# An AdaLN/FFN megakernel on one core: two blocks become one, the experts' low parts all go to VectorE, and the projection weight is loaded at the end of layer 0

### What does this kernel compute?

```python
# layer 0
h  = einsum('bct,bcd->bdt', x, weights[subjects])          # 64x64 weights chosen per item
x1 = x + ((silu(h @ gate_w.T * gate_s) * (h @ up_w.T * up_s)) @ down_w.T) * down_s
# layer 1: attention over a paged cache, a window of 256 keys and the 64 new ones
q, k, v = x1 @ Wq.T, x1 @ Wk.T, x1 @ Wv.T
q, k = rope(rms(q)), rope(rms(k))                          # 8 query heads, 4 key groups of 64
y  = softmax(mask(q @ K.T / 16)) @ V @ Wo.T                # K, V: cached rows and new rows, by block table
# layer 1: two of eight experts per token
table[e] = W with sums of atoms * importance added at 4096 places (mask_idx), one 512x512 matrix per expert
out = x1 + sum over the two chosen experts of p_e * (y @ table[e].T)   # router: y @ gate_w.T, top 2
```

### What was edited?

- The two blocks become one: each engine's second part stands behind its first part, with no barrier between. Waits take the barrier's place: POOL waits for the stores of k and v before the first gathers of new rows, and for `wr` and the filled lists before it goes on; DVE waits for the stores of q and k/v; POOL waits for x1's stores before the routed tiles. POOL's constants move in front, behind the last group's conditioning product (`proj_ps`).
- POOL's subtraction is gone. `early_stage` holds all eight pieces, so SP doesn't wait for low parts to load pieces 4 to 7. The early low parts are made by DVE in 16 halves (`early_low`, 64 columns each): four behind the last `rotate`, two behind the first `qT_copy`, and one at the end of each even unit 0 to 18.
- The late experts' pieces follow, one in each even unit: low parts in units 20 to 50, high parts in units 18 to 48, through two stage buffers instead of four; SP waits for a low part and then loads the piece two further on, ahead of that pair's store of y and load of q.
- `wo` has a place of its own in the memory that held the projection's weights; SP loads it when PE has finished the last q, k, v product, ahead of the fourth tile's stores. The transposes of `wo` go to banks 4 to 7, `wr` to bank 0; `wr` is copied by ACT, and `turn_q(0)` comes behind the product for `wr`.
- Some tiles lie elsewhere in memory (`experts_hi[2]`, `y_sb`, `woT`, `ends`, `passed`).

The diff without the moved and re-indented lines, and without the memory map:

```diff
+        EHALF = EPIECE // 2
+        HALVES = 2 * EARLY * EPIECES
+        AHEAD = 6
+        def low_item(n):
+            return n // 2 - (HALVES - AHEAD)
 # SP, last group of layer 0
-                            sp.wait_ge(early_ready, piece - 3)
-                            load_piece(piece)
+                            sp.wait_ge(early_loaded[piece % 4], 16)
+                            load_early(piece)
                     for j in range(TPG):
+                        if last and j == TPG - 1:
+                            sp.wait_ge(qkv_ps, GROUPS * TPG)
+                            sp.dma_start(wo[:, :, :], ...).then_inc(wo_loaded, 16)
                         store_qkv(j)
-                for s in q_stored + kv_stored:
+                for s in q_stored:
                     sp.wait_ge(s, 16 * (GROUPS * TPG // 2) + 16)
 # SP, layer 1
-                sp.dma_start(wo[:, :, :], ...).then_inc(wo_loaded, 16)
                 load_q(0)
+                sp.wait_ge(qT_ps, 1)
+                load_q(1)
+                sp.wait_ge(wr_ps, 1)
                 for piece in range(STAGES):
                     load_piece(piece)
-                sp.wait_ge(qT_ps, 1)
-                load_q(1)
-                for piece in range(STAGES, LATE):
-                    sp.wait_ge(experts_ready, piece - STAGES + 1)
-                    load_piece(piece)
                 for p in range(PAIRS):
+                    for at in (0, 2):
+                        i = low_item(4 * p + at)
+                        if 0 <= i < LATE - STAGES:
+                            sp.wait_ge(experts_ready, i + 1)
+                            load_piece(i + STAGES)
                     if p >= 1:
                         store_y(p - 1)
 # PE
-                turn_q(0)
                 pe.wait_ge(woT_ready, KT)
+                pe.wait_ge(qkv_copied, GROUPS * TPG + 2)
...
                 mm.then_inc(wr_ps, 1)
+                turn_q(0)
 # ACT
+                    if piece == 0:
+                        act.wait_ge(qk_ready, GROUPS * TPG + 2)
+                    if piece == PIECES:
+                        act.wait_ge(early_ready, HALVES)
...
+                act.wait_ge(wr_ps, 1)
+                act.activation(wr[:, :, :], bk(0)[:, 0:KT * E]..., ACT.Copy).then_inc(wr_ready, 1)
...
-                    if p == 0:
-                        for piece in range(at * LATE // 4, (at + 1) * LATE // 4):
-                            high_part(piece)
-                        if at == 3:
-                            act.wait_ge(experts_ready, LATE)
+                    if at % 2 == 0 and 0 <= low_item(n) + 1 < LATE:
+                        high_part(low_item(n) + 1)
 # DVE
+                def early_low(half):
+                    piece = half // 2
+                    k, r = piece // EPIECES, half % (2 * EPIECES)
+                    dve.wait_ge(early_hi, piece + 1)
+                    at = slice(r * EHALF, (r + 1) * EHALF)
+                    dve.tensor_tensor(experts_lo[k][:, :, at],
+                                      early_stage[:, piece, half % 2 * EHALF:(half % 2 + 1) * EHALF, :].rearrange("p r e -> p e r"),
+                                      experts_hi[k][:, :, at].bitcast(F32), ALU.subtract).then_inc(early_ready, 1)
+                for half in range(4):
+                    early_low(half)
                 make_mask(0)
                 make_mask(1)
                 qT_copy(0)
-                dve.wait_ge(wr_ps, 1)
-                dve.tensor_copy(wr[:, :, :], ...).then_inc(wr_ready, 1)
+                for half in range(4, AHEAD):
+                    early_low(half)
+                for s in q_stored + kv_stored:
+                    dve.wait_ge(s, 16 * (GROUPS * TPG // 2) + 16)
...
-                    if p == 0:
-                        for piece in range(at * LATE // 4, (at + 1) * LATE // 4):
-                            low_part(piece)
+                    if at % 2 == 0:
+                        if low_item(n) < 0:
+                            early_low(AHEAD + n // 2)
+                        elif low_item(n) < LATE:
+                            low_part(low_item(n))
 # POOL
-                for piece in range(EARLY * EPIECES):
-                    ...
-                    pool.wait_ge(early_hi, piece + 1)
-                    pool.tensor_tensor(experts_lo[k][:, :, at], ..., ALU.subtract).then_inc(early_ready, 1)
+                pool.wait_ge(proj_ps, GROUPS * KT)
                 pool.memset(tri[:, :], 1.0).then_inc(l1_consts, 1)
...
+                for s in kv_stored:
+                    pool.wait_ge(s, 16 * (GROUPS * TPG // 2) + 16)
+                for q in range(2):
+                    gather_new(pool, q)
+                    gather_own(pool, q)
+                pool.wait_ge(wr_ps, 1)
+                pool.wait_ge(list_filled, 16 * (LIST_ROWS // (P * 32)))
```

More of the change, by code:

```diff
@@ L367, in bass_adaln_ffn_kernel @@
         layer1_end = sbuf_map[0]
[L369 to L370 removed]
+        woT = again("woT", "x1T", (P, KT, T))
+        ends = again("ends", "prob1", (P, 2, TILES, E))
+        passed = again("passed", "prob3", (P, 2, TILES, E))
         ROWS = 4
@@ L791, in _ @@
+                for first_tile in (0, TILES):
+                    end = first_tile + TILES
+                    turn_rows(first_tile)
+                    for i in range(first_tile, end):
+                        if i + 1 < end:
+                            turn_rows(i + 1)
+                        mix(i)
             @block.scalar
@@ L903, in _, with kT_copy, qT_copy @@
                 group(GROUPS - 1, True)
+                def kT_copy(n):
+                    act.wait_ge(kT_ps, n + 1)
+                    act.activation(kT_hi[:, n % KRING, :], bk(5)[:, 0:KEYS], ACT.Copy).then_inc(kT_hi_ready, 1)
+                def qT_copy(p):
+                    act.wait_ge(qT_ps, p + 1)
+                    for gp in range(2):
+                        act.activation(qT_hi[:, gp, :, :, :].rearrange("p b h t -> p h b t"),
+                                       bk(6)[:, gp * T // 2:(gp + 1) * T // 2].rearrange("p (h b t) -> p h b t", h=2, b=2),
+                                       ACT.Copy).then_inc(qT_hi_ready, 1)
@@ new lines, in _ @@
+                dve.wait_ge(l1_consts, L1_CONSTS)
+                for n in range(2):
+                    kT_copy(n)
+                    masked(2 * n)
+                    masked(2 * n + 1)
+                kT_copy(2)
+                normalize(0)
+                normalize(1)
+                for n in range(UNITS):
+                    p, at = n // 4, n % 4
+                    if at == 3 and p >= 1:
+                        if p >= 2:
+                            place_entry(p - 2)
+                        read_logits(p - 1)
+                    if n + 2 < UNITS:
+                        masked(2 * n + 4)
+                        masked(2 * n + 5)
+                    if n + 1 < UNITS:
+                        normalize(2 * n + 2)
+                        normalize(2 * n + 3)
+                    if at == 1 and p + 1 < PAIRS:
+                        qT_copy(p + 1)
+                    if n + 3 < UNITS:
+                        kT_copy(n + 3)
+                    if n % 2 == 0 and n // 2 + 2 < B:
+                        make_mask(n // 2 + 2)
+                    if at == 0 and p >= 2:
+                        choose(p - 2)
+                    if at == 1 and p >= 2:
+                        weigh(p - 2)
+                    if at == 3 and p >= 1:
+                        rank(p - 1)
+                    if at % 2 == 0:
[3 more added lines that the diff above has]
+                            low_part(low_item(n))
@@ new lines, in _, with tstep @@
+                final = PAIRS - 1
+                choose(final - 1)
+                weigh(final - 1)
+                place_entry(final - 1)
+                read_logits(final)
+                rank(final)
+                choose(final)
+                weigh(final)
+                place_entry(final)
+                t = Count()
+                def tstep(*ins):
+                    for one in ins:
+                        one.then_inc(tile_step, 1)
+                        t.next()
+                    dve.wait_ge(tile_step, t.n)
```

939 lines of the change are left out of this document (428 added, 511 removed).

### What does the profiler show before the change?

The page is one execution under the profiler, slowest core; times in us unless marked ns, Lnnn a source line. Parts: engine busy times, 40 slices in busy tenths (PEclk is TensorE's granted clock), DMA queues, the critical chain, the costliest instruction groups (busy, mean ns, idle before and its releaser), DMA issues.

```text
span 1032.8 us, 15010 instructions
## 1 busy us (share of the span) xinstructions
PE 895.4 (87%) x4085; PEld 640.3 (62%) x4085; DVE 655.8 (63%) x1860; ACT 382.1 (37%) x868; POOL 436.6 (42%) x500
## 2 busy tenths in 40 slices
PE   6699999999999999906889999999999949986994
PEld 5688657865785687405556666666666627765773
DVE  5664598858976996882957657776776533332432
ACT  2522332133123322622956546654655401111110
POOL 4303334534444000626144555556565235543552
PEclk9599998999999999955689999999999969997997
DMA  8635543033204101515523333323432035623550
GB/s 223 226 123 208 184 183 87 1 83 82 48 1 134 65 1 60 166 61 165 160 69 97 77 86 96 95 84 95 97 95 77 22 93 154 190 68 116 185 171 20
DMA packets 66360, 109.63 MB, mean 106 GB/s; under 512 B 29811, under 2 KB 31107, under 8 KB 66158
## 3 DMA queue, kind: packets, MB, share of 16 engines
q0 software_dynamic: 30368, 54.88, 18.5%
q1 hardware_dynamic: 34974, 52.14, 16.2%
q10 hardware_dynamic: 944, 1.74, 0.7%
HBM read 97.40 MB, written 37.49 MB: 131 GB/s over the span
## 4 chain that ended last, share of the span: by engine, by line
PE 28%; DMA 12%; DVE 5%; issue 4%; ACT 2%; POOL 2%; SPq 1%; POOLq 0%; DVEq 0%
PE bank L1628 5%; PE bank L1728 5%; PE bank L1643 5%; DMA y_in<-yx_dram,mine 5%; PE bank L1617 3%; DMA q_t<-q_dram 3%; PE bank L1608 2%; DMA mine<-list_dram 2%; PE bank L1587 2%; PE bank L1637 1%; DVE experts_lo L1933 1%; PE bank L1718 1%; DMA kv_t<-kv_dram,own_new 1%; PE bank L1594 1%; DVE prob L1872 1%
## 5 line engine op out<-in xcount | busy, mean ns | idle before, releaser
L1628 PE MATMUL bank<-pT,kv_t 128*128 128x256 f32 (+1 forms) x384 | 115.0, 421 | 0.0
L739 PE MATMUL bank<-wqkv,x1T 128*128 128x512 f32 x256 | 112.1, 593 | 1.3 <-ACT x1T L845 1.3
L566 POOL DMA_INDIRECT kv_t<-kv_dram,own_new x64 | 66.4, 1038 | 82.6 <-DMA kv_t<-kv_dram,own_new 57.6
L1865 DVE CUSTOM_DVE_ANT_0 prob<-bank,mask 128x320 f32<-128x320 f32 x128 | 57.9, 488 | 64.5 <-PE bank L1608 56.9
L1767 ACT ACTIVATE pT<-bank 128x384 f32<-128x384 f32 x128 | 55.7, 487 | 108.8 <-PE bank L1617 108.2
L551 POOL DMA_INDIRECT kv_t<-in_kv_cache,own_cache x64 | 65.6, 1025 | 61.9 <-PE bank L1628 44.5
L833 ACT ACTIVATE silu<-bank,gs 128x512 f32<-128x512 f32 x44 | 30.2, 689 | 158.2 <-PE bank L706 158.1
L1837 ACT ACTIVATE zT_hi<-bank 128x512 fp32r<-128x512 f32 x44 | 26.3, 598 | 157.4 <-PE bank L1718 157.4
L739 PEld LDWEIGHTS bank<-wqkv,x1T 128*128 128x128 f32 x256 | 47.8, 190 | 57.4 <-issue 57.4
L1628 PEld LDWEIGHTS bank<-pT,kv_t 128*128 128x128 f32 (+1 forms) x384 | 64.0, 193 | 30.0 <-issue 22.2
L706 PE MATMUL bank<-hT_hi,gate_w 128*128 128x512 f32 x176 | 72.7, 413 | 6.6 <-DVE hdn L1170 5.0
(11 more groups left out here) (311 smaller groups left out, 2049.5 us busy)
## 6 DMA issues: line engine op xcount, KB each, us to landing
table_dram<-wexp POOLq DMA_DIRECT2D x16, 512.0 KB, 2.9
xr<-in_x SPq DMA_DIRECT2D x4, 1024.0 KB, 6.7
yx_dram<-x SPq DMA_DIRECT2D x16, 256.0 KB, 2.3
q_dram<-q_out SPq DMA_DIRECT2D x16, 256.0 KB, 2.1
kv_dram<-kv_out SPq DMA_DIRECT2D x16, 256.0 KB, 2.3
early_stage<-table_dram SPq DMA_DIRECT2D x8, 512.0 KB, 4.6
q_t<-q_dram SPq DMA_DIRECT2D x16, 256.0 KB
stage<-table_dram SPq DMA_DIRECT2D x16, 256.0 KB, 3.2
```

Of the source, the lines that this page charges most:

```text
L566: pool.indirect_dma_start(kv_t[q % KVB][0:rows, c, :], None, kv_dram, bass.IndirectOffsetOnAxis(own_new[0:rows, at:at + 1], 0), bounds_che ...
L739: mm = pe.matmul(bk(2 * (j % 2) + half), x1T[:, k, j * P:(j + 1) * P], wqkv[:, k, half * T:(half + 1) * T], start=(k == 0), stop=(k == KT ...
L1628: mm = pe.matmul(bk(O_BANKS[q % 2])[:, gp * 2 * P:(gp + 1) * 2 * P], kv_t[q % KVB][0:rows, c, v:v + 2 * HD], pT[0:rows, n % 2, c, :, :].re ...
L1865: dve.tensor_tensor_reduce(prob[s % PROBS][:, :], bk(s % 2)[:, 0:KEYS], mask[:, s // 4 % 2, :], MASKED, MASKED, ALU.add, ALU.min, mx[:, s ...
```

### How long did it take before?

| | |
|---|---|
| median of 3 runs | 1043.29 us |
| the profiled execution | 1034.46 us |
| its span | 1032.8 us |
| PE busy | 895.4 us (87%) |
| DVE busy | 655.8 us (63%) |
| POOL busy | 436.6 us (42%) |
| ACT busy | 382.1 us (37%) |

### What was predicted before the run?

TensorE bounds most of the loop, VectorE part of each pair, and nothing overlaps between the layers. -21.95 - 10 + 8.5 = -23.5 us takes the profiled 1034.46 to 1011, plus 8.8 gives 1020 us; range 1008 to 1034.

### Did it help?

The kernel now needs 2.6% less time.

The changed kernel took 1018.73 us (median of four runs, 1012.78 to 1030.91) beside 1043.66 us for the kernel before on the same chip: ratio 0.974, 95% interval 0.969 to 0.978. The forecast was 1020 us, in a range of 1008 to 1034. Its profiled execution took 1016.65 us.

A forecast was written before the change was run, and what follows sets the result against it.

The forecast's parts named there:

- eleven rings: Attention loop, pairs 2 to 12, each from one pair's fourth unit to the next's; 225.9 us before, 8.5 us more predicted.
- Part 1: Layer 0's last rotations: without POOL's subtractions stalling DVE's, the fourth rotation ends at 445.3 instead of 460.81, 15.5 us earlier.
- Part 2: Between the layers: no barrier and `wo` loaded early bring unit 0's score 21.95 us earlier, the rotations' gain included.
- The barrier's share: Between the layers: 3.3 us from the fourth rotation's end to `wo`'s request, counted in the bound of 18.8 us.
- Part 3: Unit 0 to pair 1's fourth unit: without sixteen low parts in pair 0, 10 us less, despite a 2.9 us gather stall.
- Part 4: Loop, pairs 0 to 12: two DVE pieces a pair, one free, one costing 1.05 us in eleven pairs; 8.5 us more.
- PE's clock falls in every pair: Rival, loop: a gap of 1.6 us halves PE's clock in eleven pairs, up to 103 us more, 1123 us; chance 0.05.
- The carry-over: Whole kernel: the runs' median lies 8.8 us above the profiled execution of 1034.46 us, carried over unchanged to the forecast.
- hidden pieces: Rival, loop: DVE's pieces fall into waits taken for PE's and cost nothing; -32 us, 1011 us; chance 0.12.
- no effect: Rival: `wo` sent no earlier, SP's queue stuck behind a store, and the loop pays 14 us more; 1043 us; chance 0.03.
- the price of 27.3 us for pieces without any slack: Rival, loop: DVE's pieces cost 27.3 us instead of 8.5, 1039 us; chance 0.16 shared with POOL as the bound.
- GpSimd as the bound: Rival, loop: gathers slowed by stage loads, 2 x 2.9 us a pair, exceed POOL's slack; 1037 us; within the shared 0.16.

The follow-up runs named there:

- e5: The changed kernel itself run again unaltered for a second profile; ratio 0.978 to the kernel before, median 1016.77 us.
- e12: The changed kernel itself run again unaltered for a third profile, on another chip; ratio 0.979 to the kernel before, median 1027.07 us.
- e3: Changed kernel with GpSimd again making the eight early subtractions under layer 0's last rotations, VectorE no early pieces; ratio 0.991 to the kernel before, median 1032.32 us.
- e6: e1 with two early pieces moved from ahead of the loop into it and queries asked for earlier; ratio 0.971 to the kernel before, median 1009.39 us.
- e9: e6's kernel with SP's old order, queries asked for behind stage loads and the store of y; ratio 0.970 to the kernel before, median 1015.74 us.
- e11: e6's kernel run once more, on another chip; ratio 0.973 to the kernel before, median 1019.57 us.
- e7: Changed kernel with the barrier between the layers put back, the weight's load still early; ratio 0.981 to the kernel before, median 1020.74 us.
- e1: Changed kernel with VectorE's first-unit piece moved to the fourth unit's head, ScalarE's high parts one even unit later; ratio 0.970 to the kernel before, median 1011.21 us.
- e4: Changed kernel with the projection weight's load behind the last tile's stores and their landing, no barrier; ratio 0.985 to the kernel before, median 1026.85 us.

### Why the prediction came out right, step by step

The stretches of the span, us, with the mean of the changed kernel's three profiles (the result's, e5's and e12's):

| stretch | before | after, mean (three) | predicted | measured |
|---|---|---|---|---|
| to the last projection's end | 437.50 | 434.38 (431.25, 435.98, 435.91) | 0 | -3.1 |
| to unit 0's score | 51.01 | 27.83 (27.73, 27.47, 28.29) | -21.95 | -23.2 |
| to the fourth unit of pair 1 | 48.44 | 39.79 (41.01, 39.46, 38.90) | -10 | -8.65 |
| eleven rings, pairs 2 to 12 | 225.87 | 242.64 (243.62, 235.38, 248.91) | +8.5 | +16.8 |
| the rest of the span | 269.98 | 271.76 (271.39, 272.41, 271.49) | 0 | +1.8 |
| median of the runs over the span | 10.5 | 4.5 (3.7, 6.1, 3.6) | 0 | -6.0 |
| sum | | | -23.5 | -22.4 |

**Part 1** was right: the fourth rotation ends 7.74 us behind the last projection, predicted 7.8, and e3 shows the cause.

**Part 2** was right to 1.3 us. The weight was asked for 2.0 us behind the last projection (433.27; predicted 1.7) and landed in 5.3 us, not 6.9. It and the gathers do meet (0.34 us at 448.73), and the two pieces do hold `kT_copy(0)`; moving them out gave 1.5 us (e6, e9, e11). The barrier's share, taken as 3.3, is 3.4 (e7).

**Part 3** gave 8.65 of 10. The stall on item 4's gather is 3.42 us (predicted 2.9). What I left out is what it does next: the clock is at 0.50 from 487 to 494 in the first profile, and the units behind the stall run at half speed. No experiment takes this part by itself; it is read from the trace. (The prediction names item 1's values; with four tiles it is item 0's that item 4 waits for, and these end in unit 2, as it says.)

**Part 4** is the term that was mis-sized. Its mechanism holds: one piece is free, the other costs most of its length, TensorE's wait grows to 1.4 to 1.6 us where nothing else is late. The 19 rings of the three profiles that have no fall average 21.19 us; the kernel before's ten, 20.32. That is 0.87 a ring and 9.6 in eleven, where I had 8.5. The other 7 us are falls: 14 in 33 rings, where the kernel before's profile has one in 11. In the sum I had put them at nothing, on the strength of 0.99 over the old loop, and given them only a rival of their own, "PE's clock falls in every pair", with a condition (a gap of 1.6 us) that was met and a price (9.4 us a pair) that was not: a fall of 3 to 4 us costs its ring 1.1 to 1.9 us, a longer one 3.6 to 4.8. A rival with both ends, never and always, was the wrong form; it should have been a term of the sum, some falls at 1 to 5 us each.

What TensorE did before a fall: over eleven profiles (the kernel before, the changed kernel's three, e1 to e4, e6, e9 and e11) I added up its gaps of 0.25 us or more in each of pairs 2 to 14, counting those that begin ahead of the fall where there was one. Put in order of that sum, the 47 rings with the least have 4 falls, the next 47 have 20, and the 49 with the most 28. That speaks for the theory's second half; it is a count and not a test, and e9, with the wait ahead of the third unit's score mostly down to 0.4 to 0.8 us and still six falls, shows that this wait is only one of such gaps, beside those for q_t, for the keys and, there, ahead of `ab,tri`. That the longer wait brings the falls is therefore argued and not shown.

**The carry-over.** I took the 8.8 us by which the kernel before's median lay over its profiled execution as unchanged. For the changed kernel it is 2.1, 4.5 and 2.0. That error of 6.0 us offsets most of part 4's 8.3, and so the sum came out within 2 us of the runs. An execution of the kernel before that was quieter than its usual one would explain both at once, and the record speaks for it. Of the 45 runs of that kernel on the three chips of the experiments, 44 took longer than the profiled 1034.46 us, and 37 had a lower mean granted clock than its 0.926 (their median is 0.922). Then the two errors come from one profile, as too low a base for part 4 and as the 8.8 us, and the number of falls that the change adds is smaller than one against 14 makes it look. There is no second profile of the kernel before, so how much of the quiet lay in the eleven rings stays open. The range had room for either error; that the sum came so near is luck, unless the two are one.

The other rivals: hidden pieces fell with the clean rings at 21.2, no effect with the weight's early landing, and the price of 27.3 us for pieces without any slack with the 16.8. GpSimd as the bound fell with its own waits for TensorE between 500 and 728 (us in total, times, longest):

```profile
POOL kv_t L532 <- PE bank L931: 26.5, 10, 5.8
```

### To carry to other kernels

Where two engines hand a loop to each other, find which half each owns; the same work costs most of its length in one half and less in the other (in rings without a fall 0.87 us against 0.2 to 0.6 here), but look for the wait that the new place makes. Price a new wait on TensorE also by what the clock does behind it, as a frequency times a price, and take both from more than one execution: falls here went from two to six in the same program. And compare like with like: one profiled execution lay 8.8 us below the median of its runs, and another 8.1 us above (e3).

### What did the hardware show beyond that?

- A fall of the granted clock lasts 3 to 4 us, sometimes 7 to 14 (14 in e3's pair 7); in e12's pair 3 the clock was down for 10 us, and that ring took 25.98 us at a mean clock of 0.80.
- GpSimd's issue of a gather is often longer when it starts while VectorE is at one of its pieces. In the changed kernel's three profiles 30 of 63 such gathers took over 1.2 us, up to 1.86; of the 61 during which a piece began four did, and of the 344 beside no piece one. None was lengthened by more than the length of a piece, which was the prediction's bound. The lock of e3 in the other direction would explain it, but why it spares half of them is not shown. The first of these gathers starts beside the pieces of 449.78, the second behind them:

```profile
450.83 1.82 POOL L532 DMA_INDIRECT kv_t<-in_kv_cache,own_cache  x1 [0.30 <-issue]
452.96 1.00 POOL L532 DMA_INDIRECT kv_t<-in_kv_cache,own_cache  x1 [0.30 <-issue]
```
